# Expert bias loads spread over eight steps, the first shared product moved ahead of attention's last transposes, and shared rows added singly at the end

**Profile.** The page is one execution under the profiler, slowest core; times in us unless marked ns, Lnnn a source line. Parts: engine busy times, 40 slices in busy tenths (PEclk is TensorE's granted clock), DMA queues, the critical chain, the costliest instruction groups (busy, mean ns, idle before and its releaser), DMA issues.

```text
span 697.2 us, 16817 instructions
## 1 busy us (share of the span) xinstructions
PE 658.7 (94%) x4658; PEld 618.8 (89%) x4659; DVE 522.2 (75%) x1072; ACT 391.5 (56%) x1245; POOL 440.3 (63%) x519
## 2 busy tenths in 40 slices
PE   8988999999999999867999999999999999999994
PEld 7877898888898888857999999999999999999993
DVE  4887877889987987788998766666666666666775
ACT  4976878777787778736554443444434444444441
POOL 4835555745587777673464277767777777775295
PEclk9999999999999999988999999999999999999999
DMA  8201353255457887426621355544444444455596
GB/s 253 39 9 38 129 191 101 89 161 175 120 130 145 168 139 139 112 83 133 148 62 41 77 76 71 75 74 75 73 70 73 71 75 75 73 100 99 140 396 235
DMA packets 77044, 79.03 MB, mean 113 GB/s; under 512 B 21738, under 2 KB 70228, under 8 KB 76980
## 3 DMA queue, kind: packets, MB, share of 16 engines
q1 hardware_dynamic: 56932, 53.66, 30.0%
q0 software_dynamic: 15760, 18.96, 16.8%
q10 hardware_dynamic: 4288, 5.64, 2.4%
HBM read 47.22 MB, written 31.01 MB: 112 GB/s over the span
## 4 chain that ended last, share of the span: by engine, by line
PE 64%; DMA 10%; ACT 8%; DVE 7%; issue 5%; POOL 4%; SPq 0%; ACTq 0%; DVEq 0%; POOLq 0%
PE ps L1331 51%; DMA slots_scratch<-record,slot 7%; PE ps L1540 4%; ACT prob L816 3%; PE ps L1396 2%; PE ps L1532 2%; POOL slots_scratch L719 2%; PE ps L1377 2%; DMA xin<-in_x 1%; DVE hmax L1108 1%; PE ps L1435 1%; DMA xrow<-xn_scratch,slots 1%; PE ps L1362 1%; ACT pTh L853 1%; DMA wk_raw<-in_L_xattn_Wk 1%
## 5 line engine op out<-in xcount | busy, mean ns | idle before, releaser
L776 POOL DMA_INDIRECT acc_scratch<-yrow,slots x71 | 113.0, 1591 | 67.1 <-ACT yrow L982 55.7
L982 ACT ACTIVATE yrow<-ps,slots 128x256 f32<-128x256 f32 x71 | 33.7, 474 | 147.6 <-PE ps L1331 147.6
L1331 PE MATMUL ps<-AU,pTh 128*128 128x256 f32 x512 | 101.2, 290 | 0.0
L1254 DVE TENSOR_TENSOR uv<-ps,b 128x704 f32<-128x704 f32 x71 | 63.3, 892 | 47.1 <-PE ps L1331 47.1
L1331 PE MATMUL ps<-w13h,uxTh 128*128 x284 | 97.7, 344 | 0.0
L1331 PE MATMUL ps<-AU,xTh 128*128 128x512 f32 x256 | 95.6, 418 | 0.0
L719 POOL DMA_INDIRECT slots_scratch<-record,slot x64 | 69.1, 1080 | 38.1 <-DMA slots_scratch<-record,slot 24.9
L1331 PE MATMUL ps<-w13h,uxTl 128*128 x284 | 91.6, 323 | 0.0
L1331 PE MATMUL ps<-w13l,uxTh 128*128 x284 | 91.3, 322 | 0.0
L769 POOL DMA_INDIRECT xrow<-xn_scratch,slots x71 | 70.3, 991 | 27.3 <-issue 20.1
L1331 PEld LDWEIGHTS ps<-AU,pTh 128*128 128x128 f32 x512 | 82.3, 191 | 0.0
(11 more groups left out here) (239 smaller groups left out, 1969.4 us busy)
## 6 DMA issues: line engine op xcount, KB each, us to landing
sums<-acc_scratch SPq DMA_DIRECT2D x16, 512.0 KB, 11.4
w_raw<-in_L_ffn_w SPq DMA_DIRECT2D x16, 352.0 KB, 4.5
xin<-in_x SPq DMA_DIRECT2D x32, 128.0 KB, 2.7
xres<-in_x SPq DMA_DIRECT2D x32, 128.0 KB, 3.0
acc_scratch<-x SPq DMA_DIRECT2D x32, 128.0 KB, 2.4
xn_scratch<-xn SPq DMA_DIRECT2D x32, 128.0 KB, 2.9
xn2T_scratch<-xn2T SPq DMA_DIRECT2D x32, 128.0 KB, 4.1
xrow<-xn2T_scratch SPq DMA_DIRECT2D x32, 128.0 KB, 4.0
```

What stands on the lines that cost most here:

```text
L776: pool.indirect_dma_start(acc_dram[u % 2], bass.IndirectOffsetOnAxis(ap=slots[:, u, 0:1], axis=0), yrow[:, m % YRING, :], None, compute_op ...
L982: act.activation(yrow[:, y, :], ps[:, 6 + m % 2, 0:D], ACT.Copy, scale=slots[:, bass.ds(u, 1), 1].bitcast(F32)).then_inc(y_ok, 1)
L1254: dve.tensor_tensor(uv[:, :, :], ps[:, 1 + 2 * p:3 + 2 * p, 0:H], bias, ALU.add).then_inc(bias_ok, 1)
L1331: last = pe.matmul(out, stationary(k, a), moving(k, b), start=(k == 0 and i == 0 and not begun), stop=(k == n - 1 and i == len(PARTS) - 1) ...
```

**Starting point.**

| what | value |
|---|---|
| time, median of 3 runs | 704.18 us (702.06 to 705.72) |
| the profiled execution's own time | 698.92 us |
| its span | 697.2 us |
| granted TensorE clock, mean | 0.983 of full speed |
| busy: PE, PEld | 658.7 us (94%), 618.8 us (89%) |
| busy: DVE, ACT, POOL | 522.2 us (75%), 391.5 us (56%), 440.3 us (63%) |
| mean DMA rate | 113 GB/s |

**Task.**

```python
def _L0_xattn_ref(x, context, Wq, Wk, Wv, Wo, bo):
...
    scores = jnp.einsum('bqhd,bkhd->bhqk', q, k) * scale
    attn = jax.nn.softmax(scores, axis=-1)
    out = jnp.einsum('bhqk,bkhd->bqhd', attn, v).reshape(B, Nq, h * dh)
    return out @ Wo + bo
...
def _L0_ffn_ref(x, gate_w, gate_b, w1, b1, w3, b3, w2, b2, sw1, sb1, sw3, sb3, sw2, sb2):
...
    scores = jax.nn.softmax(xf @ gate_w.T, axis=-1)
    _, idx = lax.top_k(scores + gate_b, K)          # K = 2 of E = 8
...
    h = silu((x @ w1 + b1) * (x @ w3 + b3))         # each expert, H = 352
    oe = h @ w2 + b2
    y = sum of the two chosen oe, weighted by their scores
    z = _expert(xf, sw1, sb1, sw3, sb3, sw2, sb2)   # the shared expert
    return y + z
...
x = x + _L0_xattn_ref(_layernorm(x), ctx_768, ...)
x = x + _L0_ffn_ref(_layernorm(x), ...)
```

**Change tried.** It does the following:

- The 16 loads of the experts' biases `b13`, which SyncE issued in one block before the rows of shared units 8 to 19, are issued two at a time behind the row loads of units 8 to 15.
- The product `UV` of shared unit 0 is issued by TensorE in attention's step 36, ahead of the transposes of the last normalised tile. ScalarE and VectorE split the rows of units 0 and 1 at the end of attention's steps 35 and 36. The high parts of `w2` are made one step later.
- From step 104 on, TensorE does a step's `H` ahead of its `Y`, and unit 101 keeps its hidden rows in the buffer of `uxTh` and `uxTl`, which is free by then, so that `H` and `Y` of neighbouring units need not wait for one another.
- Eight of the last shared rows are added to `sums` one by one (128x256 each) in steps 98 to 102, in place of two additions of 128x1024 in steps 102 and 103.

```diff
@@ -464,6 +464,12 @@
 
             return sum_order.index(q) + 1
 
+        def hidden_of(t):
+
+            if isinstance(t, int) and t == NALL - 2:
+                return tuple(a[:, :, :].rearrange("p a d -> p (a d)")[:, 0:H3] for a in (uxTh, uxTl))
+            return hTh[:, :], hTl[:, :]
+
         def s_bank(p):
             return (1, 6)[p]
 
@@ -570,10 +576,6 @@
             sp.wait_ge(O_ok, NT)
             sp.wait_ge(lg_ok, NT)
             sp.wait_ge(x2_ok, NT)
-            for e in range(E):
-                for i, b in enumerate((b1, b3)):
-                    sp.dma_start(b13[:, e, i * H:(i + 1) * H],
-                                 b[e, :].rearrange("(a h) -> a h", a=1).to_broadcast([P, H])).then_inc(b13_in, 16)
             def unit_slots(u):
                 wait(sp, slots_in[u % RING], 16 * (u // RING))
                 row = sp.value_load(unit_row[0:1, u:u + 1], min_val=0, max_val=(BLOCKS - 1) * P)
@@ -581,6 +583,11 @@
 
             for t in range(RING, NA):
                 shared_x(t)
+                e = t - RING
+                if e < E:
+                    for i, b in enumerate((b1, b3)):
+                        sp.dma_start(b13[:, e, i * H:(i + 1) * H],
+                                     b[e, :].rearrange("(a h) -> a h", a=1).to_broadcast([P, H])).then_inc(b13_in, 16)
             sp.wait_ge(eid_ok, 1)
             for i in range(FLIGHT):
                 sp.wait_ge(scat_out[i], 16 * len(range(i, TOP * NT, FLIGHT)))
@@ -930,6 +937,11 @@
                 tile_step(s, par)
                 for n in high_at.get(s, ()):
                     high13(n // KD, n % KD)
+                t = s - (NT + 3)
+                if t in (0, 1):
+                    act.wait_ge(O_ok, NT)
+                    act.wait_ge(xrow_in[t], 16)
+                    act.activation(uxTh[:, t, :], xrow[:, t, :], ACT.Copy).then_inc(uxTh_ok, 1)
                 if s == 9:
                     act.wait_ge(sw_in, 80)
                     act.activation(ws13h[:, :, :], ws13[:, :, :], ACT.Copy).then_inc(sw_hi, 1)
@@ -989,7 +1001,7 @@
                         wait(act, Y_ok, t + 1)
                         act.activation(zrow[:, t - R1, :], ps[:, 6 + m % 2, 0:D], ACT.Copy).then_inc(z_row_ok, 1)
                 t = s
-                if has(t, NALL):
+                if has(t, NALL) and not (isinstance(s, int) and s < 2):
                     p = m % 2
                     if is_routed(t, routed):
                         wait(act, X_ok, t - R0 + 1)
@@ -1002,16 +1014,19 @@
                 t = s - 3
                 if has(t, NALL):
                     wait(act, H_ok, t + 1)
-                    wait(act, Y_ok, t)
-                    act.activation(hTh[:, :], ps[:, 5, 0:H3], ACT.Copy).then_inc(hTh_ok, 1)
+                    if isinstance(t, int) and t == NALL - 2:
+                        act.wait_ge(UV_ok, NALL)
+                    else:
+                        wait(act, Y_ok, t - 1 if isinstance(t, int) and t == NALL - 1 else t)
+                    act.activation(hidden_of(t)[0], ps[:, 5, 0:H3], ACT.Copy).then_inc(hTh_ok, 1)
                 t = s - 2
                 if has(t, NALL):
                     p = m % 2
                     wait(act, z_ok, t + 1)
                     act.activation(hid[:, p, 0:H], hid[:, p, 0:H], ACT.Silu).then_inc(h_ok, 1)
-                if isinstance(s, int) and 1 <= s < 1 + E // 2:
-                    high2(2 * s - 2)
-                    high2(2 * s - 1)
+                if isinstance(s, int) and 2 <= s < 2 + E // 2:
+                    high2(2 * s - 4)
+                    high2(2 * s - 3)
                 if isinstance(s, int) and 8 <= s < 8 + E - EARLY13:
                     high13(s - 8 + EARLY13, 0)
                     high13(s - 8 + EARLY13, 1)
@@ -1206,6 +1221,10 @@
                               chosen[:, :, :], gv[:, :, 0:n], rank[:, :, :])
                 for n in low_at.get(s, ()):
                     low13(n // KD, n % KD)
+                t = s - (NT + 3)
+                if t in (0, 1):
+                    dve.wait_ge(uxTh_ok, t + 1)
+                    dve.tensor_tensor(uxTl[:, t, :], xrow[:, t, :], f32(uxTh[:, t, :]), ALU.subtract).then_inc(uxTl_ok, 1)
 
             def low13(e, k):
                 wait(dve, w13_hi, KD * e + k + 1)
@@ -1216,6 +1235,7 @@
                 flat = [a[:, e, :, :].rearrange("p c d -> p (c d)") for a in (w2l, w2_raw, w2h)]
                 dve.tensor_tensor(flat[0], flat[1], f32(flat[2]), ALU.subtract).then_inc(w_lo, 1)
 
+            z_rows = {R1 + 7: (0,), R1 + 8: (1,), R1 + 9: (2, 3), R1 + 10: (4, 5), R1 + 11: (6, 7)}
             unit_low_at = {15: (10,), 16: (11,), 17: (12,), 18: (13,), 19: (14, 15)}
             dve.wait_ge(small_in, 80)
             steps(NT, 2, 6, begin_step, begun=3)
@@ -1237,8 +1257,12 @@
                 t = s - 3
                 if has(t, NALL):
                     wait(dve, hTh_ok, t + 1)
-                    wait(dve, Y_ok, t)
-                    dve.tensor_tensor(hTl[:, :], ps[:, 5, 0:H3], f32(hTh[:, :]), ALU.subtract).then_inc(hTl_ok, 1)
+                    if isinstance(t, int) and t == NALL - 2:
+                        dve.wait_ge(UV_ok, NALL)
+                    else:
+                        wait(dve, Y_ok, t - 1 if isinstance(t, int) and t == NALL - 1 else t)
+                    high, low = hidden_of(t)
+                    dve.tensor_tensor(low, ps[:, 5, 0:H3], f32(high), ALU.subtract).then_inc(hTl_ok, 1)
                 t = s - 1
                 if has(t, NALL):
                     p = (m + 1) % 2
@@ -1250,6 +1274,8 @@
                     else:
                         bias = bs13[:, :].rearrange("p (a h) -> p a h", a=2)
                     wait(dve, UV_ok, t + 1)
+                    if isinstance(t, int) and t == 0:
+                        dve.wait_ge(xn2_ok, NT)
                     wait(dve, z_ok, t)
                     dve.tensor_tensor(uv[:, :, :], ps[:, 1 + 2 * p:3 + 2 * p, 0:H], bias, ALU.add).then_inc(bias_ok, 1)
                     wait(dve, bias_ok, t + 1)
@@ -1260,14 +1286,13 @@
                 if isinstance(s, int) and s in unit_low_at:
                     for n in unit_low_at[s]:
                         low13(n // KD, n % KD)
-                q = s - NALL + NT // QUAD - 2 if isinstance(s, int) else -1
-                if NA // QUAD <= q < NT // QUAD - 1:
-                    z0 = (q - NA // QUAD) * QUAD
-                    row = sums[:, 0, q, :, :].rearrange("p a d -> p (a d)")
+                for z in z_rows.get(s, ()) if isinstance(s, int) else ():
+                    q, i = divmod(NA + z, QUAD)
                     dve.wait_ge(both_ok, summed(q))
-                    dve.wait_ge(z_row_ok, z0 + QUAD)
-                    dve.tensor_tensor(row, row, zrow[:, z0:z0 + QUAD, :].rearrange("p a d -> p (a d)"),
-                                      ALU.add).then_inc(out_ok, 1)
+                    dve.wait_ge(z_row_ok, z + 1)
+                    last = dve.tensor_tensor(sums[:, 0, q, i, :], sums[:, 0, q, i, :], zrow[:, z, :], ALU.add)
+                    if i == QUAD - 1:
+                        last.then_inc(out_ok, 1)
 
             dve.wait_ge(lg_ok, NT)
             dve.wait_ge(O_ok, NT)
@@ -1377,6 +1402,15 @@
                         last = pe.matmul(ps[:, 0, 0:E], xn2T[:, p, k * P:(k + 1) * P], gateT[:, k, :],
                                          start=(k == 0), stop=(k == KD - 1))
                     last.then_inc(R_ok, 1)
+                if s == NT + 4:
+                    pe.wait_ge(exp_ok, NT)
+                    pe.wait_ge(sw_lo, 2)
+                    pe.wait_ge(uxTl_ok, 1)
+                    for g in range(2):
+                        last = product(ps[:, 1 + g, 0:H],
+                                       lambda k, part: (uxTh, uxTl)[part][:, 0, k * P:(k + 1) * P],
+                                       lambda k, part: (ws13h, ws13l)[part][:, k, g * H:(g + 1) * H], KD)
+                    last.then_inc(UV_ok, 1)
                 t = s - 1
                 if has(t, NT):
                     scores(t, (par + 1) % 2, 1).then_inc(S_ok, 1)
@@ -1508,6 +1542,19 @@
                         both = pe.value_load(step_experts[0:1, bass.ds(s - R0, 1)], min_val=0, max_val=E * E - 1)
                     e_y = both // E
 
+                def hidden():
+                    t = s - 3
+                    if has(t, NALL):
+                        p = (m + 1) % 2
+                        wait(pe, h_ok, t + 1)
+                        wait(pe, hTl_ok, t)
+                        for k in range(KH):
+                            last = pe.transpose(ps[:, 5, k * P:(k + 1) * P], hid[:, p, k * P:(k + 1) * P], ident[:, :])
+                        last.then_inc(H_ok, 1)
+
+                late = isinstance(s, int) and s > NALL
+                if late:
+                    hidden()
                 t = s - 4
                 if has(t, NALL):
                     p = m % 2
@@ -1522,7 +1569,7 @@
                         wait(pe, last_ok, t - 1 - RD)
```

(14 more changed lines are left out.)

**Estimate beforehand.** TensorE is busy 94% of the span, but where the change acts other chains set the time: logits through scatters to the first routed tile, and the final stores. 704.2 - 0.7 - 0.3 = 703.2 us, range 699 to 707.5.

**Effect.** The edit cost 0.79% of the run time.

The changed kernel is slower: 710.17 us in the median against 705.07 us for the kernel before, timed again beside it. The ratio is 1.0079, with a 95% interval of 1.0056 to 1.0102, which is some 5.6 us. The ratio leaves out the executions in a slower state, and so differs from the quotient of the medians. The profiled execution took 709.39 us, with a span of 707.6 us and a mean granted clock of 0.980.

The account below looks back on a forecast made before the run.

Parts of the forecast that it names:

- The delay of the last logits: End of attention: the early shared product pushes the last tile's transposes and last logits back 1.5 to 3 us, taken as 2.3.
- I give the chain 3 us back: Scatters to first routed tile: spread bias loads leave first scatters freer, hinder later ones longer; booked as 3 us gained.
- The 8.96 us: Record scatters after the last logits: what a wait for a scatter was said to cost while bias loads are in flight.
- The net of -0.7 us at the first routed tile: Start of the routed tiles: 2.3 us for later logits minus 3 us given back by spread loads, so 0.7 us sooner.
- TensorE gets ahead of the chain: End of attention: the earlier 3.7 us product only puts TensorE ahead of a later-starting chain, so is not worth 3.7 us.
- The -0.3 us at the end: Kernel's tail: last sum perhaps some 2 us sooner, but stores wait for GpSimd's sums, so only 0.3 us gained.
- The slower way that the prediction named: Scatter chain: spread loads merely prolong slow scatters while logits 3 us late delay all; about 707.5 us, chance of slower 0.13.

**Why the prediction was wrong.**

- **The main cause.** The routed half of the kernel starts when a chain is through: last logits, 30 record scatters with at most three in flight, slots, first gather. The change made that chain end later, mainly by putting the early shared product ahead of the transposes that the last logits need: the product's move alone, in the kernel before, cost 4.7 of the 5.6 us (a ratio of 1.0067, with an interval of 1.0037 to 1.0096). TensorE waited 4.96 us for the first routed unit against 1.12, and that unit took 5.68 us, at the lower clock, against 3.61. That the loss sits mostly there is shown by six scatters in flight instead of three: the changed kernel went from 1.0079 of the kernel before to 0.9981, with the logits as late as ever, and the kernel before with the same edit to 0.9970. Once the chain no longer sets the start, the change costs 0.1%, within the uncertainty, which by an estimate from the two intervals reaches to some 0.5%.
- **The delay of the last logits, put at 1.5 to 3 us and taken as 2.3.** The mechanism was right and this term too small: 3.26 us (gate matmul to gate matmul, 7.49 us against 4.23). The prediction's own numbers give more than it booked: a low operand ready at 310.2 and a product of 3.7 us end at 313.9, which is 3.4 us behind the transposes' old start at 310.50. The start and the length were well placed (311.65 us, in an execution whose attention ran 1.5 us later, and 3.86 us).
- **"I give the chain 3 us back"** for the spread loads. This is the step that failed. The loads spread, and nothing else, made no difference (1.0005 of the kernel before, 0.9971 to 1.0039). The 30 scatters took 62.7 us in that run and 63.2 in the changed kernel, against 59.9 in the one profile of the kernel before, and 63.9 where only the logits were delayed and the loads left in one block, so the profiles show no gain and do not put the longer chain down to the loads either. The 8.96 us on which the gain was built was the time from one scatter's issue to its landing; GpSimd's longest idle time between scatters was 5.7 us. It fell to 3.9, but GpSimd waited 27.2 us in all for those 30 scatters, against 23.6 before. The prediction had itself said that the bytes are the same, and then booked a gain.
- **The net of -0.7 us at the first routed tile.** In the profiles it became +4.8 us: 3.3 for the logits, 1.5 for the longer way from them to the first unit. What the wait does to the clock was left out: behind the 4.96 us the granted clock was 0.50, and the first unit took 2.1 us more.
- **That TensorE gets ahead of the chain** did not come either. It reached the first routed unit 76.96 us behind the gate matmuls of the tile before, against 76.00: it waited 2.6 us for the routing of the last tiles where it had waited 1.3, and the second shared unit's first product took 3.86 us at a clock of 0.50 where it had taken 2.08. With the product behind the last gate matmuls TensorE did come 3 us sooner, and then waited 6.4 us.
- **The -0.3 us at the end.** In the kernel before the stores did wait for GpSimd's sums, and the two wide additions put back into the changed kernel moved its ratio only from 1.0079 to 1.0073. But the short additions were no help: with GpSimd adding at the same time each took 958 ns, where a quarter of a wide one is 439 ns (1757 / 4), so that the last steps grew from 3.33 us to as much as 5.0 and the last addition became what the stores wait for. In the profiles the tail is 1.2 us longer. The multiplication that forms `hid`, whose two inputs lie in SBUF, the on-chip memory, as well, took 960 ns beside GpSimd's sums and 526 ns in the same execution from 328 to 380 us, where GpSimd only issues transfers. The Trainium skill, page "SBUF — State Buffer", section "Who interferes with whom", says that a VectorE instruction with two SBUF inputs contends with a GpSimd instruction that reads SBUF, and that the second to issue blocks; these numbers agree with that, though no run took GpSimd's sums away.
- **The slower way that the prediction named**, late logits before scatters that get no relief, at 707.5 us, is the one that came nearest, at 710.17 us. It had been given a chance of 0.13, and left out the slow first unit and the longer tail.
- **What stays open.** The early product alone costs 4.7 us (ratio 1.0067) and an equal delay of the logits without it 1.5 us (1.0021, 0.9988 to 1.0054), while the product moved behind the gate matmuls, with no delay, leaves 1.0026 in the changed kernel. The intervals overlap, and each chain's length is known from one profile (59.9 to 65.4 us with three in flight; the 59.9 comes from an execution 6 us below its kernel's median). How the loss divides between later logits and a longer chain behind them is not settled. With six in flight the routed units still begin 77.3 us behind the gate matmuls of the tile before in the changed kernel and 75.8 in the kernel before, so a small part may be TensorE's own later arrival.

**What to carry to other kernels.**

Before work is moved into an idle stretch of the busiest engine, look at what waits for that engine's next instruction: here 3.3 us of delay fell on the head of a 60 us chain, and where TensorE did come 3 us sooner, it bought only a longer wait. Where a chain of small transfers sets a start, look at how many are in flight: here six instead of three took 30 scatters from 63 us to 48, while the order of the large loads beside them changed nothing that could be measured. Splitting one wide VectorE addition into short ones was not free while GpSimd added too: 958 ns for each quarter, against 439.

**What the runs showed of the hardware that was not expected.**

With the same other transfers the 30 scatters took 45.0 us in the kernel before with six in flight (314.11 to 359.10) and 59.9 us with three, so the pace with three was not the DMA engines' limit alone. VectorE's additions of 128x256 from SBUF took 955 to 964 ns each in the tail of the changed kernel, all eight alike. GpSimd's own additions had a median of 903 ns there and 740 ns in the kernel before, but all 32 together took no longer, 859 ns each in the mean against 893.
